# Attention: maximum tiles shared out by the pairs' weights, and their causal mask as a matmul on TensorE

### Which function is being tuned?

```python
q = (x @ Wq).reshape(B, T, H, Dh)          # B 4, T 2048, H 16, Dh 32; x already normed
k = (x @ Wk).reshape(B, T, H, Dh)
v = (x @ Wv).reshape(B, T, H, Dh)
scores = jnp.einsum('bthd,bshd->bhts', q, k)
scores = scores * jnp.tril(jnp.ones((T, T)))
attn = softmax(scores / T ** 0.5, axis=-1)
out = jnp.einsum('bhts,bshd->bthd', attn, v).reshape(B, T, H * Dh) @ Wo
```

### Which lines change?

`side_plan` gives each pair a number of maximum tiles in proportion to a weight, the columns that TensorE goes through in that pair in units of 512, where it gave the same number to each; a tile comes ahead of a score where it came behind one; the spread moves to the end of the pair before a step's first, and "behind" to the end of the second pair, both ahead of the tops. The mask of a diagonal tile is added in PSUM by a second matmul, the identity times a 128 x 128 bf16 mask, on the tile's last 128 columns; VectorE then takes a plain maximum of every tile.

```diff
+def passes(starts):
+    return [sum(RT * min(CH, (RT * (c + 1) - j) * P) * (3 - j % 2) for j in (2 * q, 2 * q + 1)) // CH + 2 - 3 * (q == 1)
+            for c in [s % TC for s in range(len(starts) - 1)] for q in range(PAIRS_OF[c])]
 def side_plan(starts):
+    weights = passes(starts)
+    weighed = [sum(weights[:p]) for p in range(pairs + 1)]
...
     for p in range(pairs):
-        rate = max([-(-(due[q] - done[-1]) // (q - p)) for q in range(p + 1, pairs + 1) if due[q] > done[-1]], default=0)
-        done.append(min(behind[-1], done[-1] + rate))
+        rate = max([(due[q] - exact) / (weighed[q] - weighed[p]) for q in range(p + 1, pairs + 1)])
+        loaded = max(s for s in range(steps) if s < TC or starts[s - TC + 1] + 2 <= p)
+        exact = min(behind[loaded + 1], exact + max(0, rate) * weights[p])
+        done.append(math.ceil(exact - 1e-6))
...
-        first = [s for s in range(steps) if starts[s] == p]
+        first = [s for s in range(steps) if starts[s] == p + 1]
...
-            if q == 0:
-                spots[q] += [use("spread", s) for s in first]
-            if q == 1:
-                spots[q] += [use("behind", s) for s in second]
-            if q == 2:
+            if q == HG:
                 spots[q] += [use("turn", s) for s in turns]
...
+        spots[2 * HG] += [use("spread", s) for s in first] + [use("behind", s) for s in second]
...
             def take_max(u):
-                if masked:
-                    nc.vector.tensor_tensor_reduce(scores, scores, mask_qk[:, CH - width:CH], 1.0, FAR, ALU.add, ALU.max,
-                                                   to).then_inc(side_read, 1)
-                else:
-                    nc.vector.tensor_reduce(to, scores, AX.X, ALU.max).then_inc(side_read, 1)
+                nc.vector.tensor_reduce(maxima[:, u.step % TC, h, tb, sc + 1:sc + 2], ps_side[:, u.bank, 0:width],
+                                        AX.X, ALU.max).then_inc(side_read, 1)
...
             def max_tile(u):
-                nc.tensor.matmul(ps_side[:, u.bank, 0:width], q_stack[0:QK_ROWS, c, h, tb * P:(tb + 1) * P],
-                                 k_stack[0:QK_ROWS, par, h, sc * CH:sc * CH + width], start=True, stop=True)\
-                    .then_inc(side_ready, 1)
+                last = nc.tensor.matmul(ps_side[:, u.bank, 0:width], q_stack[0:QK_ROWS, c, h, tb * P:(tb + 1) * P],
+                                        k_stack[0:QK_ROWS, par, h, sc * CH:sc * CH + width], start=True, stop=not masked)
+                if masked:
+                    last = nc.tensor.matmul(ps_side[:, u.bank, width - P:width], ident_b[:, :], mask_qk[:, :],
+                                            start=False, stop=True)
+                last.then_inc(side_ready, 1)
...
                 for q in range(2 * HG):
-                    take_scores(p, q // HG, q % HG)
                     for u in plan[p][q]:
                         use_side(u)
+                    take_scores(p, q // HG, q % HG)
+                for u in plan[p][2 * HG]:
+                    use_side(u)
```

More of the change, by code:

```diff
@@ L3 @@
 from concourse.alu_op_type import AluOpType as ALU
+import math
 from contextlib import ExitStack
@@ L366, in side_plan @@
         due[p] = max(due[p], due[p - 1])
-    done = [due[0]]
+    done, exact = [due[0]], due[0]
     for p in range(pairs):
-        rate = max([-(-(due[q] - done[-1]) // (q - p)) for q in range(p + 1, pairs + 1) if due[q] > done[-1]], default=0)
-        done.append(min(behind[-1], done[-1] + rate))
+        rate = max([(due[q] - exact) / (weighed[q] - weighed[p]) for q in range(p + 1, pairs + 1)])
+        loaded = max(s for s in range(steps) if s < TC or starts[s - TC + 1] + 2 <= p)
+        exact = min(behind[loaded + 1], exact + max(0, rate) * weights[p])
+        done.append(math.ceil(exact - 1e-6))
     assert done[-1] == behind[-1]
@@ L391, in side_plan @@
                 turned += 1
+    start.append(use("spread", 0))
     plan = []
     for p in range(pairs):
-        spots = [[] for _ in range(2 * HG)]
+        spots = [[] for _ in range(2 * HG + 1)]
         n = done[p + 1] - done[p]
-        first = [s for s in range(steps) if starts[s] == p]
+        first = [s for s in range(steps) if starts[s] == p + 1]
         second = [s for s in range(steps) if starts[s] + 1 == p]
@@ L490, in attend @@
         later = sb("later", [P, P])
-        mask_qk = sb("mask_qk", [P, CH], BF16)
+        mask_qk = sb("mask_qk", [P, P], BF16)
+        ident_b = sb("ident_b", [P, P], BF16)
         ps_scores = pb("ps_scores", [P, BANKS, CH])
@@ L632, in _ @@
             step(pool.memset(mask_qk[:, :], 0.0))
-            corner = mask_qk[:, CH - P:CH]
-            step(pool.affine_select(out=corner, in_=corner, compare_op=ALU.is_ge, fill=FAR,
+            step(pool.affine_select(out=mask_qk[:, :], in_=mask_qk[:, :], compare_op=ALU.is_ge, fill=FAR,
                                     base=0, pattern=[[-1, P]], channel_multiplier=1))
@@ L638, in _ @@
                                     base=0, pattern=[[-1, P]], channel_multiplier=1))
+            step(pool.tensor_copy(ident_b[:, :], ident[:, :]))
             step(pool.memset(neg_max[:, :], 0.0))
@@ L723, in take_max @@
             def take_max(u):
-                h, tb, sc, width, masked = tile(u)
+                h, tb, sc, width, _ = tile(u)
                 dve.wait_ge(side_ready, u.number + 1)
-                to = maxima[:, u.step % TC, h, tb, sc + 1:sc + 2]
-                scores = ps_side[:, u.bank, 0:width]
-                if masked:
-                    nc.vector.tensor_tensor_reduce(scores, scores, mask_qk[:, CH - width:CH], 1.0, FAR, ALU.add, ALU.max,
-                                                   to).then_inc(side_read, 1)
-                else:
-                    nc.vector.tensor_reduce(to, scores, AX.X, ALU.max).then_inc(side_read, 1)
+                nc.vector.tensor_reduce(maxima[:, u.step % TC, h, tb, sc + 1:sc + 2], ps_side[:, u.bank, 0:width],
+                                        AX.X, ALU.max).then_inc(side_read, 1)
             def negate(u):
@@ L801, in _ @@
                         read_side(u)
-                    if q == HG:
+                    if q == 2 * HG:
                         for s in ended(p, 4):
@@ L848, in _ @@
                     max_high(u)
+            weight(0)
             for p in range(PAIRS):
@@ L851, in _ @@
                     exps(p, q // HG, q % HG)
-                    if q == 1:
-                        for s in begun(p, 0):
-                            weight(s)
+                    if q == 2 * HG - 1:
+                        for u in plan[p][2 * HG]:
+                            if u.kind == "spread":
+                                weight(u.step)
                     if q == 3:
@@ L886, in max_tile @@
                 s, c, par = u.step, u.step % TC, u.step // TC % 2
-                h, tb, sc, width, _ = tile(u)
+                h, tb, sc, width, masked = tile(u)
                 if u.tile == 0:
@@ L899, in spread @@
             def spread(u):
+                if u.step == 0:
+                    pe.wait_ge(const_ready, 2)
                 pe.wait_ge(nm_stored, 64 * (u.step + 1))
@@ L942, in _ @@
                 use_side(u)
-            pe.wait_ge(const_ready, 2)
             for p in range(PAIRS):
                 for q in range(2 * HG):
-                    take_scores(p, q // HG, q % HG)
                     for u in plan[p][q]:
                         use_side(u)
+                    take_scores(p, q // HG, q % HG)
+                for u in plan[p][2 * HG]:
+                    use_side(u)
                 if p >= 1:
```

### What does the profiler show before the change?

How to read it: one execution, slowest core, us unless ns; L and a number is a source line. 1 busy time by engine, 2 the same in 40 slices (tenths; PEclk the granted TensorE clock), 3 DMA queues, 4 the chain that set the end, 5 groups by cost and what they waited for, 6 DMA issues and landing times. The chain is left out here.

```text
span 3430.7 us, 52769 instructions
## 1 busy us (share of the span) xinstructions
PE 3206.6 (93%) x18220; PEld 1946.1 (57%) x18220; DVE 2217.7 (65%) x5309; ACT 1516.8 (44%) x3153; POOL 2041.1 (59%) x1525
## 2 busy tenths in 40 slices
PE   7999998999999999999999999999999995699997
PEld 6888887444545455454555555545555541178886
DVE  5343433867777677676776767767777650368888
ACT  2222221355555555555556555555555553011111
POOL 0000002376676776777677777677676775069999
PEclk9999998899999999999999999999999997799999
DMA  4454545413223233232332323314323202354542
GB/s 181 174 190 177 190 177 177 96 45 92 73 78 91 64 82 79 67 94 67 88 73 57 94 70 85 90 48 98 76 67 91 55 30 71 134 176 162 178 166 89
DMA packets 245080, 359.53 MB, mean 105 GB/s; under 512 B 45236, under 2 KB 82100, under 8 KB 244328
## 3 DMA queue, kind: packets, MB, share of 16 engines
q1 hardware_dynamic: 244840, 356.48, 34.8%
HBM read 219.00 MB, written 134.75 MB: 103 GB/s over the span
## 5 line engine op out<-in xcount | busy, mean ns | idle before, releaser
L823 ACT ACTIVATE probs<-ps_scores 128x512 f32<-128x512 f32 (+3 forms) x2560 | 1217.8, 542 | 979.6 <-PE ps_scores L874 967.7
L681 POOL TENSOR_TENSOR probs<-probs 128x1024 f32<-128x1024 f32 (+2 forms) x640 | 1228.7, 1940 | 508.6 <-PE ps_top L925 508.6
L732 DVE TENSOR_REDUCE maxima<-ps_side 128x1 f32<-128x512 f32 x1536 | 997.2, 682 | 357.1 <-PE ps_side L891 356.8
L891 PE MATMUL ps_side<-k_stack,q_stack 96*128 96x512 f32 (+3 forms) x2560 | 1025.1, 408 | 79.5 <-DVE later_v L757 26.0
L874 PE MATMUL ps_scores<-q_stack,k_stack 98*128 98x512 f32 (+3 forms) x2560 | 972.8, 390 | 7.7 <-ACT probs L823 6.4
L891 PEld LDWEIGHTS ps_side<-k_stack,q_stack 96*128 96x128 f32 x2560 | 490.4, 192 | 369.1 <-DVE maxima L732 150.1
L874 PEld LDWEIGHTS ps_scores<-q_stack,k_stack 98*128 98x128 f32 x2560 | 484.4, 190 | 350.0 <-issue 217.0
L729 DVE CUSTOM_DVE_ANT_0 ps_side<-ps_side,mask_qk 128x128 f32<-128x128 f32 (+3 forms) x1024 | 493.8, 495 | 143.0 <-PE ps_side L891 142.0
L925 PE MATMUL ps_top<-probs,v_in 128*32 128x512 f32 (+3 forms) x5120 | 541.2, 541 | 0.0
L936 PE MATMUL ps_bottom<-probs,ones 128*32 128x512 f32 (+1 forms) x2560 | 308.2, 554 | 3.3 <-POOL probs L681 3.3
L151 POOL TENSOR_TENSOR var_eps<-moments,eps 128x4 f32<-128x4 f32 x16 | 3.2, 200 | 498.3 <-DVE moments L178 498.3
(11 more groups left out here) (159 smaller groups left out, 3601.2 us busy)
## 6 DMA issues: line engine op xcount, KB each, us to landing
qk_scr<-qk_out SPq DMA_DIRECT2D x128, 512.0 KB, 2.8
q_stack<-qk_scr SPq DMA_DIRECT2D x192, 256.0 KB, 5.2
k_stack<-qk_scr SPq DMA_DIRECT2D x192, 256.0 KB, 4.6
x_in<-in_L_attn_x SPq DMA_DIRECT2D x32, 1024.0 KB, 9.7
att_scr<-att_out SPq DMA_DIRECT2D x64, 512.0 KB, 2.7
attT<-att_scr SPq DMA_DIRECT2D x32, 1024.0 KB, 8.0
v_scr<-v_out SPq DMA_DIRECT2D x64, 256.0 KB, 2.0
v_in<-v_scr SPq DMA_DIRECT2D x16, 1024.0 KB, 5.8
```

Of the source, the lines that this page charges most:

```text
L681: pool.tensor_tensor(probs[:, one, hs, w0:CH], probs[:, one, hs, w0:CH], probs[:, other, hs, w0:CH], ALU.add).then_inc(pair_summed, 1)
L732: nc.vector.tensor_reduce(to, scores, AX.X, ALU.max).then_inc(side_read, 1)
L823: nc.scalar.activation(probs[:, probs_buffer(p, half), h, w0:CH], ps_scores[:, n % BANKS, w0:CH], ACT.Exp, scale=SCALE).then_inc(probs_rea ...
L891: nc.tensor.matmul(ps_side[:, u.bank, 0:width], q_stack[0:QK_ROWS, c, h, tb * P:(tb + 1) * P], k_stack[0:QK_ROWS, par, h, sc * CH:sc * CH ...
```

### What were the times without the change?

| | |
|---|---|
| time, median of 3 runs | 3427.56 us (3427.0 to 3432.71) |
| profiled execution, its own time | 3432.47 us |
| its span in the trace | 3430.7 us |
| TensorE matmuls busy | 3206.6 us (93%), 18,220 instructions |
| VectorE busy | 2217.7 us (65%), 5,309 instructions |
| ScalarE busy | 1516.8 us (44%) |
| GpSimd busy | 2041.1 us (59%) |

### Faster or slower?

Change in run time: +1.0%.

| | before | after |
|---|---|---|
| time, median | 3430.14 us (3427.0 to 3432.91) | 3464.65 us (3460.11 to 3472.26) |
| ratio | | 1.0102 (95%: 1.0089 to 1.0114) |
| profiled execution, its own time; span | 3432.47; 3430.7 us | 3460.11; 3458.4 us |
| attention, first maximum tile to last sum, in the trace | 2289.7 us | 2317.7 us |

The account below looks back on a forecast made before the run. TensorE was taken to set the attention's end, so waits taken out of its stream were set against added work: 3427.6 - 230 (waits) + 123 (mask matmuls) = 3320 us, range 3255 to 3390.

Parts of the forecast that it names:

- 230 us of waits: TensorE's stream in the attention: moved uses 93 us, waits for maxima most of 90, late exponentials perhaps 50, together about 230.
- late exponentials: TensorE's waits in the attention: exponentials, less crowded in longer pairs, may give 50 us more.
- The spread of the maxima and the sums of later v, moved ahead of the tops and bottoms: At a step's start: banks used when nobody needs them, removing waits for ScalarE's weight and later_v, 64 x 1.46 = 93 us.
- Sharing tiles by the pairs' own time and a plain reduce on VectorE: Tiles' weight loads: 90 us counted as lost to maxima, mostly in short pairs at a step's end; most of it goes.
- The masks cost 0.12 us each, 123 us: TensorE's stream: 1,024 masked tiles get one more 128-column matmul, 0.12 us each, adding 123 us.
- The other side: Added matmuls cost 0.25 us each, half the waits stay: 256 us against 115, about 3570 us; slower had chance 0.10.

### Why was the prediction wrong?

The forecast was 3320 us, 3.1% faster; the kernel took 3464.65 us, 1.0% slower, and outside the range.

Two steps failed. The forecast took 230 us of waits out of TensorE's stream, and by the starts of matmuls 69 us went. About 72 of the 161 us that are missing are waits for VectorE's maxima, which were to go almost wholly when the tiles were shared out by weight and VectorE was spared the mask, and stayed. 38 us are a new wait, for VectorE's reading of the transposed maxima, which the forecast put at nothing because it did not look for it. Of the rest, 32 us are late exponentials that remained and 33 us are gaps that no wait explains; 14 us went the other way, as the moved uses took out more than was forecast.

The main cause of the slowdown is the wait that the change brought in. The transpose of the maxima moved from behind the third score of a pair to ahead of the fifth, and the uses of the side banks moved ahead of the scores on TensorE, but ScalarE still reads the transpose behind the exponential of the score that TensorE makes after it. VectorE stands in line behind that reading, and the three banks stay taken. With ScalarE's order alone put right the kernel took 3413.92 us, 51 us less, which is more than the whole slowdown and 0.5% faster than before the change. With the transpose also moved to the start of the pair it took 3386.90 us, 27 us less again and 1.3% faster than before the change; the kernel before did not have that place either, so these 27 us are not all a cost of the change. The Trainium skill, "TensorE: Matmul & The Clock Gate", section "Architectural detail: the array is 16× 32×32, not 1× 128×128", says that ScalarE and VectorE take their instructions strictly in order. The trace agrees: at one such place VectorE is idle for 1.33 us in front of its own reading of the transpose, with two tiles ready behind it.

Point by point:

- *The spread of the maxima and the sums of later v, moved ahead of the tops and bottoms, take out 93 us of waits for ScalarE's weight and VectorE's later_v.* Right in kind and about right in size. With both put back the changed kernel took 3549.58 us, so the move is worth 85 us, of which 14 to 20 go with a lower granted clock in that run (0.970 against 0.976, an estimate from runs of one kernel at different clocks).
- *Sharing tiles by the pairs' own time and a plain reduce on VectorE remove most of 90 us of waits for maxima.* Here the prediction failed first. By the starts of matmuls these waits went from 153 to 137 us, and by another division of the same gaps from 107 to 117; the idle time of the tiles' weight loads for the maxima rose from 170.5 to 190.0 us. Sharing moved them: 45 us left the short last pairs and 46 us came up in the long ones, and with eight tiles in every pair the kernel took 3461.89 us, the same as with the weights. The plain reduce gave VectorE only 8 or 9 ns a tile, because the masked form's last record runs beside the next reduce. In a burst of tiles and scores VectorE needs 0.60 us for a full tile, TensorE 0.48 for a tile and its score; once the three banks are used up, the pace is VectorE's, and more tiles in a long pair mean more waiting there.
- *Nothing is said of the transposed maxima.* This is the second step that failed. TensorE's waits for VectorE's reading of them went from 16 to 54 us, and ScalarE's order, which made them, cost 51 us of time.
- *Late exponentials give 50 us.* They gave 18 (39.5 to 22.0 us).
- *The masks cost 0.12 us each, 123 us.* About right as work in the stream (100 to 116 us in all), too high as a cost: without any mask the kernel took 3430.91 us, 34 us less than with them, because two thirds of the time that TensorE is spared come back, 57 us of it, by the starts of matmuls, as waits for a bank that VectorE has yet to read. With the mask on VectorE it took 3435.10 us; moving it to TensorE costs 30 us and buys nothing.
- *The other side: masks of 0.25 us and half of the waits left.* Not what happened; the waits for the maxima did stay, but the masks were cheap.

The parts, each taken back by itself from the changed kernel, are -85 us (spread and sums of later v), +51 (ScalarE's order), +30 (masks from VectorE to TensorE) and +3 (sharing, within its error): -1 us together, where +35 was measured. What is left, 36 us, stays open: up to 27 us may lie in the transpose's place, 14 to 20 in the clock of the run with spread and sums put back, and the tile's place ahead of its score was not tried by itself. Parts taken back one at a time need not add up either. The mask on VectorE together with ScalarE's order put right was not tried.

The Trainium skill, "Perfetto Trace Analysis", section "Identifying Performance Opportunities", under "Optimization Strategy", takes a gap that repeats on the engine that should be saturated as a sign that there may be too few buffers. The 0.51 us that each long pair still loses to the maxima repeat in this way from pair to pair; a fourth bank was not tried, so whether more buffers would cure it no run here shows.

### What carries over to other kernels?

When uses of a shared buffer are reordered on one engine, every engine that reads them in order must get the same order, and the chain from a use to its release has to be walked through each reader's queue; here the order on ScalarE alone was worth 51 us. Where one engine's pace within a burst makes another wait for buffers, sharing the work out differently can move the wait and leave it as long, as it did here (45 us gone, 46 us come), and extra work on the waiting engine costs only what the wait does not cover (34 us for 100 us of masks). Before work is taken off an engine, its price is read from start to start, not from the sum of overlapping records.

### What did the runs show of the hardware?

VectorE's masked maximum (add, then maximum in one pass) is recorded for 512 columns as 0.70 us of work plus a 0.14 us reading of the accumulator, but the next reduce starts together with that reading. From start to start the masked form takes 207, 340, 473 and 606 ns for 128, 256, 384 and 512 columns and the plain maximum 198, 331, 465 and 598 ns: 8 or 9 ns more at each of the four widths.

On TensorE the mask's weight load is not taken ahead like the others. The load of a tile starts with the matmul of the score ahead of it (2046.63 below), and so does the load of the score with the mask's matmul (2047.11), while the bf16 load of the mask starts 0.23 us behind the start of the tile's matmul and just ahead of its own. Weight loads and matmuls of the kernel after:

```profile
2046.63 0.19 PEld L899 LDWEIGHTS ps_side<-k_stack,q_stack 96*128 96x128 f32 x1
2046.63 0.40 PE L882 MATMUL ps_scores<-q_stack,k_stack 98*128 98x512 f32 x1
2046.87 0.40 PE L899 MATMUL ps_side<-k_stack,q_stack 96*128 96x512 f32 x1
2047.10 0.10 PEld L902 LDWEIGHTS ps_side<-mask_qk,ident_b 128*128 128x128 bf16 x1 [0.28 <-issue]
2047.11 0.20 PEld L882 LDWEIGHTS ps_scores<-q_stack,k_stack 98*128 98x128 f32 x1
2047.11 0.23 PE L902 MATMUL ps_side<-mask_qk,ident_b 128*128 128x128 bf16 x1
2047.14 0.48 PE L882 MATMUL ps_scores<-q_stack,k_stack 98*128 98x512 f32 x1
2047.46 0.40 PE L899 MATMUL ps_side<-k_stack,q_stack 96*128 96x512 f32 x1
```

The mask and the score behind it take 0.35 us here, from 2047.11 to 2047.46, where a score alone takes 0.24: a 128-column bf16 matmul costs 0.11 us in this stream, about half of a 512-column one. That the late load is the reason is not shown.
